# Recommender forward pass: the early softmax split between GpSimd and VectorE, and tile 14's last steps placed behind the last dots

### Which function is being tuned?

```python
fm = linear_part + 0.5 * (square(embeddings.sum(1)) - square(embeddings).sum(1)).sum(1)
x = concatenate([embeddings.reshape(B, 5 * 64), visual @ visu_w.T + visu_b], axis=1)
x = relu(x @ w1.T + b1)      # 384 -> 512
x = relu(x @ w2.T + b2)      # 512 -> 512
x = x @ w3.T + b3            # 512 -> 2
return softmax(fm + x, axis=1)
```

### What does the change do?

Of the six VectorE operations of the early softmax, four (the sum of logits, the subtraction, the sum of the exponentials, the product) are issued by GpSimd; the maximum and the reciprocal stay on VectorE, at later places, and four semaphores pass the steps between the engines. VectorE goes from the dots of tile 13 straight to those of tile 14. Tile 14's reciprocal and product (`alone_probs(0)`) stand behind the last dots. The sum of base and first-half dots (`last_base`) is issued ahead of the wait for the second half's products.

```diff
@@ GpSimd
+            both = lambda x: x.rearrange("p (t a) -> p t a", a=1).to_broadcast([P, ALONE, 2])
+            pool.wait_ge(dots_done, ALONE)
+            pool.wait_ge(base_done, 1)
+            nc.gpsimd.tensor_tensor(out=logits[:], in0=mlp[:, 0:ALONE, :], in1=base[:, 0:ALONE, :],
+                                    op=ALU.add).then_inc(early_logits, 1)
+            pool.wait_ge(early_top, 1)
+            nc.gpsimd.tensor_tensor(out=shifted[:], in0=logits[:], in1=both(top[:]),
+                                    op=ALU.subtract).then_inc(logits_shifted, 1)
+            pool.wait_ge(exp_done, 1)
+            nc.gpsimd.tensor_tensor(out=denom[:, 0:ALONE], in0=expd[:, 0:ALONE, 0], in1=expd[:, 0:ALONE, 1],
+                                    op=ALU.add).then_inc(early_sums, 1)
+            pool.wait_ge(early_inv, 1)
+            nc.gpsimd.tensor_tensor(out=probs[:, 0:ALONE, :], in0=expd[:, 0:ALONE, :], in1=both(inv[:, 0:ALONE]),
+                                    op=ALU.mult).then_inc(probs_done, 1)
@@ VectorE
             output_dots(TILES - 3)
-            both = lambda x: x.rearrange("p (t a) -> p t a", a=1).to_broadcast([P, ALONE, 2])
-            dve.wait_ge(dots_done, ALONE)
-            dve.wait_ge(base_done, 1)
-            link(nc.vector.tensor_tensor(logits[:], mlp[:, 0:ALONE, :], base[:, 0:ALONE, :], ALU.add))
-            link(nc.vector.tensor_tensor(top[:], logits[:, :, 0], logits[:, :, 1], ALU.max))
-            nc.vector.tensor_tensor(shifted[:], logits[:], both(top[:]), ALU.subtract).then_inc(logits_shifted, 1)
-            dve.wait_ge(exp_done, 1)
-            link(nc.vector.tensor_tensor(denom[:, 0:ALONE], expd[:, 0:ALONE, 0], expd[:, 0:ALONE, 1], ALU.add))
-            link(nc.vector.reciprocal(inv[:, 0:ALONE], denom[:, 0:ALONE]))
-            nc.vector.tensor_tensor(probs[:, 0:ALONE, :], expd[:, 0:ALONE, :], both(inv[:, 0:ALONE]),
-                                    ALU.mult).then_inc(probs_done, 1)
...
             output_dots(ALONE)
+            dve.wait_ge(early_logits, 1)
+            nc.vector.tensor_tensor(top[:], logits[:, :, 0], logits[:, :, 1], ALU.max).then_inc(early_top, 1)
             dve.wait_ge(dots_done, ALONE + 1)
             alone_shift(0, base[:, ALONE, :])
             for half in range(2):
                 hc = slice(half * HALF, (half + 1) * HALF)
-                dve.wait_ge(l2_ready, TILES - 1 + half + 1)
                 if half:
                     dve.wait_ge(half_done, 1)
                     link(nc.vector.tensor_tensor(last_base[:], base[:, TILES - 1, :], half_dots[:], ALU.add))
+                dve.wait_ge(l2_ready, TILES - 1 + half + 1)
                 for j in range(2):
...
                 last.then_inc(half_done, 1)
-                if not half:
-                    alone_probs(0)
             dve.wait_ge(half_done, 2)
             alone_shift(1, last_base[:])
+            dve.wait_ge(early_sums, 1)
+            nc.vector.reciprocal(inv[:, 0:ALONE], denom[:, 0:ALONE]).then_inc(early_inv, 1)
+            alone_probs(0)
             alone_probs(1)
```

More of the change, by code:

```diff
@@ L216, in rec_program @@
         exp_done = sem("exp_done")
+        early_logits = sem("early_logits")
+        early_top = sem("early_top")
+        early_sums = sem("early_sums")
+        early_inv = sem("early_inv")
         alone_low = sem("alone_low")
```

### Where does the old version spend its time?

One profiled execution on the slowest core, in us unless ns is written; L12 is line 12 of the kernel. 1 busy time (PEld: TensorE's weight loads), 2 busy tenths in 40 slices (PEclk: granted clock), 3 DMA queues, 4 the chain that ended last, 5 costly groups with the idle time before them and its releaser, 6 DMA issues.

```text
span 93.7 us, 1469 instructions
## 1 busy us (share of the span) xinstructions
PE 84.8 (91%) x490; PEld 70.5 (75%) x491; DVE 68.0 (73%) x183; ACT 49.3 (53%) x157; POOL 39.6 (42%) x45
## 2 busy tenths in 40 slices
PE   4949988799999999999999999999999999999900
PEld 1307836687998988898889888988898889878800
DVE  3407658989997997398539953985399986298971
ACT  0197647509499671875187518751775152940110
POOL 4178018778777877777787100000009610100000
PEclk9999999999999999999999999999999999999995
DMA  2989988999999987210000000000000000000000
GB/s 54 337 287 325 309 103 269 379 346 275 238 154 101 46 31 21 14 8 1 1 1 1 1 0 0 7 0 0 0 0 0 0 0 0 0 7 0 0 0 11
DMA packets 5289, 7.79 MB, mean 83 GB/s; under 512 B 1621, under 2 KB 2081, under 8 KB 5282
## 3 DMA queue, kind: packets, MB, share of 16 engines
q1 hardware_dynamic: 4112, 6.63, 20.2%
q0 software_dynamic: 1024, 0.54, 16.9%
q10 hardware_dynamic: 146, 0.53, 1.7%
HBM read 7.68 MB, written 0.02 MB: 82 GB/s over the span
## 4 chain that ended last, share of the span: by engine, by line
PE 65%; DVE 14%; DMA 10%; ACT 5%; issue 2%; POOL 1%; ACTq 0%; DVEq 0%
PE ps_l L776 14%; PE ps_l L779 13%; PE ps_l L778 13%; DMA user_rows<-user_emb,emb_idx 7%; PE ps_xa L712 5%; DVE dot_sink L556 4%; PE ps_h L728 3%; PE ps_h L729 3%; PE ps_h L735 3%; PE ps_h L739 3%; PE ps_h L736 3%; DMA ids<-user_ids 3%; DVE h_lo L538 2%; DVE w_lo L569 2%; PE ps_fm L761 2%
## 5 line engine op out<-in xcount | busy, mean ns | idle before, releaser
L776 PE MATMUL ps_l<-w_hi,h_hi 128*128 128x512 f32 x60 | 24.0, 400 | 0.9 <-DVE h_lo L538 0.9
L779 PE MATMUL ps_l<-w_hi,h_lo 128*128 128x512 f32 x60 | 23.7, 395 | 0.0
L778 PE MATMUL ps_l<-w_lo,h_hi 128*128 128x512 f32 x60 | 23.7, 395 | 0.0
L556 DVE SCALAR_TENSOR_TENSOR dot_sink<-ps_l,out_b 128x512 f32<-128x512 f32 x24 | 15.6, 687 | 10.1 <-PE ps_l L779 10.1
L282 POOL DMA_INDIRECT user_rows<-user_emb,emb_idx x16 | 16.3, 1020 | 7.2 <-issue 4.4
L301 POOL DMA_INDIRECT fm_rows<-fm_user,fm_idx x16 | 15.7, 983 | 4.9 <-issue 4.9
L776 PEld LDWEIGHTS ps_l<-w_hi,h_hi 128*128 128x128 f32 x60 | 11.3, 188 | 3.6 <-DVE h_lo L538 1.4
L779 PEld LDWEIGHTS ps_l<-w_hi,h_lo 128*128 128x128 f32 x60 | 11.3, 188 | 2.8
L778 PEld LDWEIGHTS ps_l<-w_lo,h_hi 128*128 128x128 f32 x60 | 11.3, 188 | 2.1
L348 ACT ACTIVATE xa_hi<-ps_xa 64x256 fp32r<-64x256 f32 x7 | 2.7, 381 | 16.2 <-PE ps_xa L712 16.2
L538 DVE SCALAR_TENSOR_TENSOR h_lo<-ps_h,h_hi 128x512 fp32r<-128x512 f32 x16 | 10.3, 681 | 0.4 <-ACT h_hi L380 0.4
(11 more groups left out here) (117 smaller groups left out, 166.2 us busy)
## 6 DMA issues: line engine op xcount, KB each, us to landing
vis_in<-visual SPq DMA_DIRECT2D x8, 256.0 KB, 9.2
lookup_in<-lookup_inputs SPq DMA_DIRECT2D x8, 256.0 KB, 9.5
w_raw<-w SPq DMA_DIRECT2D x4, 256.0 KB, 6.4
out_b<-out_rows SPq DMA_DIRECT2D x1, 768.0 KB, 10.9
fold_w_sb<-fold_w ACTq DMA_DIRECT2D x1, 512.0 KB, 3.4
w_raw<-hidden_w SPq DMA_DIRECT2D x1, 256.0 KB, 5.2
user_rows<-user_emb,emb_idx POOLq DMA_INDIRECT x16, 8.8
fm_rows<-fm_user,fm_idx POOLq DMA_INDIRECT x16
```

Of the source, the lines that this page charges most:

```text
L556: last = nc.vector.scalar_tensor_tensor(out=dot_sink[:, tile % 4, j, :], in0=rows, scalar=0.0, in1=w3_b[:, j, :], op0=ALU.max, op1=ALU.mul ...
L776: nc.tensor.matmul(o, hi, r(w2_hi[:, k, :]), start=(k == 0 and tile < ADDED_TILES), stop=False, skip_group_check=True)
L778: nc.tensor.matmul(o, hi, r(w2_lo[:, k, :]), start=False, stop=False, skip_group_check=True)
L779: last = nc.tensor.matmul(o, r(h_lo[:, parity, k, tc]), r(w2_hi[:, k, :]), start=False, stop=(k == KT - 1), skip_group_check=True)
```

### What were the times without the change?

| what | value |
|---|---|
| median of 3 runs | 96.56 us (96.52 to 97.98) |
| profiled execution, its own time | 95.47 us |
| its span in the trace | 93.7 us |
| TensorE busy | 84.8 us, 91% |
| VectorE busy | 68.0 us, 73% |
| ScalarE busy | 49.3 us, 53% |
| GpSimd busy | 39.6 us, 42% |
| VectorE: dots of tile 13 end | 85.44 us |
| VectorE: early softmax | 85.47 to 87.06 us |

### What did the forecast say?

VectorE was taken to set the time at the end, TensorE just ahead. Last dots some 0.8 us earlier, less 0.25 to 0.3 spilling over, gave net 0.5 less: from 96.56 to 96.05 us, range 95.5 to 96.7.

### Faster or slower?

The kernel now needs 0.85% more time.

The changed kernel takes 96.33 us in the median of 20 executions, against 96.16 us for 20 of the kernel before: 0.17 us more. The ratio is 1.0085, with a 95% interval of 1.0051 to 1.0118.

The account below looks back on a forecast made before the run.

Parts of the forecast that it names:

- the early softmax holds up the dots of tile 14: Near the kernel's end, VectorE starts tile 14's dots at 86.97 us; the change lets them start about 86.2, 0.77 earlier.
- The last dots start 0.8 us earlier: Last half's dots on VectorE start at about 88.95 us instead of 89.78; TensorE's end at 88.87 allows little more.
- The early reciprocal and tile 14's steps spill 0.25 to 0.3 us: Behind the last dots, 0.7 us of VectorE work fills a 0.45 us idle gap; 0.25 to 0.3 spills over.
- GpSimd's operations are short: In the early softmax, each takes at most 0.46 us; GpSimd's last ends by 91.0, VectorE's last product about 91.3.
- the time falls by 0.5 us: Whole kernel: net 0.5 us less with the output transfer unchanged, from 96.56 to 96.05 us.
- The strongest way to slower: GpSimd's small broadcast operations take 1.7 us each; last product ends at 92.2, kernel about 96.95 us; no separate chance given.

### Why was the prediction wrong?

The main cause of the outcome: GpSimd's last product came to end only 0.42 us ahead of VectorE's last, and the program then had to wait for GpSimd's closing drain, the record with which that engine closes the program and which ends 2.70 us after its last operation. From TensorE's last product to VectorE's it became 0.81 us shorter, but the program's end waited 0.66 us for that drain, and 0.26 us more were spent outside the recorded span (the execution's time less its span). The sum is 0.11 us slower; the medians say 0.17, which agrees but proves little, as the kernel before alone had medians of 95.85, 96.05 and 96.16 us in three comparisons. That the time lies within the predicted 95.5 to 96.7 us owes something to luck: VectorE gained 0.3 us more than was forecast, and two costs that the forecast did not have, 0.92 us together, took back more than all of its 0.81.

- *In the kernel before VectorE sets the end, and the early softmax holds up the dots of tile 14: right.* Before, those dots began 0.84 us after their products were complete; after, 0.04.
- *The last dots start 0.8 us earlier, with TensorE's end as the next limit: right.* They began 0.91 us after TensorE's end before, and 0.11 after, now waiting for it.
- *The early reciprocal and tile 14's steps spill 0.25 to 0.3 us past the wait for the last exponential: wrong in size.* None spilled, and this is the 0.3 us by which VectorE gained more than the forecast's 0.5. From the start of the last exponential to the last reciprocal it was 0.42 us before and after. The three operations took 0.57 us in the changed kernel, from 90.83 to 91.40, where 0.7 had been added up; the two reciprocals among them, with no wait between, began only 0.15 apart. And the first began ahead of the exponential (90.95), so that 0.54 us were free until the last reciprocal at 91.37.
- *GpSimd's operations are short and its last ends ahead of VectorE's: right.* They took 0.21 to 0.24 us each, and the last ended at 91.38, VectorE's at 91.80.
- *So the time falls by 0.5 us, the output transfer unchanged: this is the step that failed.* The transfer was unchanged (SyncE waited 1.1 us for it before and after), but the end was taken to be VectorE's last product plus that transfer. The end follows the later of two things, the landing of the transfer and the end of GpSimd's drain, which comes 2.70 us behind GpSimd's last operation. Before, GpSimd finished at 82.06 us and its drain was over, about 9 us ahead of the end. With the product moved 1.2 us ahead (counted from TensorE's end), still on GpSimd, the stretch from TensorE's last product to the end fell from 4.67 to 3.94 us; with the product on VectorE, to 4.16; and one useless addition at the end of the old kernel lengthened it from 4.81 to 6.21, while the same addition over 6 us earlier left it at 4.82.
- *The strongest way to slower was sought in the length of GpSimd's operations: the right engine, the wrong cost.* It is not how long they take but how late the last one ends.

Not in the prediction at all was the time outside the span: 1.82 us in the kernel before, 2.08 in the changed one. One more small addition on GpSimd, even at 74.6 us where nothing waits for it, moves it to 2.09 (mean of 8 executions); one more on VectorE leaves it at 1.80 (2 executions). Why a change of GpSimd's program does that is open; only additions were tried, none of them a removal.

The 0.78 us by which TensorE ended later in the changed kernel's trace isn't ascribed to the change. TensorE's program is the same in the eight kernels traced, and its end lies anywhere from 88.61 to 90.93 us, latest in a kernel whose only edit was one VectorE addition at the very end. The changed kernel's trace shows a granted clock of 0.82 from 5 to 10 us and 0.84 from 10 to 15, where the kernel before had 1.00: it fell to 1.2 GHz (0.50 between 9 and 11.5 us) after TensorE had idled 2.09 us for the bias (1.49 before). The dip does not come with the change: the three traces of the kernel before with one GpSimd addition show it too (0.80 to 0.86 in these windows), and the two of the changed kernel with its last product moved do not (1.00). Nor is it shown to set the time: the changed kernel's executions with a mean clock of 0.997 to 1.0 were no shorter as a group, with spans of 93.6 to 95.8 us, against 94.1 to 94.8 at up to 0.98.

### What carries over to other kernels?

In these runs the program ended where the last engine had closed, and not always where the output had landed: before a last small step is given to an idle GpSimd, add the 2.7 us measured here to the end of that step and compare it with the end of the output transfer. If it is later, move that step ahead or keep it on the engine that ends last anyway; here the same product, 1.2 us sooner, no longer held the end. Where starts scatter more than the gain, compare stretches that begin behind the scatter, here from TensorE's last product.

### What did the runs show of the hardware?

GpSimd's closing drain ended 2.68 to 2.70 us after its last operation in eight traces, whether that operation was an add of 128 columns at 82 us or a product of 28 at 91. SyncE's closing drain took 0.007 us.

Small VectorE operations with no wait between them overlapped: in the changed kernel a reciprocal of 0.23 us that began at 90.83 had the next one beginning at 90.98. And the time outside the recorded span is narrow enough within one kernel (1.76 to 1.91 us over 19 executions) to show a difference of 0.26 us that the whole times, spread over 2.6 us in the same executions, could not.
